# A new order in the front and a rebuilt end in a two-layer attention kernel on eight cores

### Which function is being tuned?

```python
qkv = xs @ W_proj + b_proj                       # xs: (b, 1024, 128)
q, k, v = jnp.split(qkv.reshape(b, s, 8, 48), 3, axis=-1)
w = jax.nn.softmax(jnp.einsum('bshd,bthd->bsth', q, k) * SCALE, axis=2)
x = (jnp.einsum('bsth,bthd->bshd', w, v) @ W_out + b_out + xs)
...
qkv = conv1x1(x, w_qkv)
agg = conv_grouped(conv_depthwise5x5(qkv, w_dw), w_pw)
q, k = relu(...), relu(...)                      # of [qkv, agg], heads of 8
v = pad(v, one row of 1.0)
out = einsum('bhde,bhen->bhdn', einsum('bhdn,bhen->bhde', v, k), q)
out = out[:, :, :-1] / (out[:, :, -1:] + EPS)
return x + conv1x1(out, w_proj)
```

### What does the change do?

It rewrites the order of nearly all steps. In the front it puts five more `warm` products between the maxima, takes `qf` ahead of `kf`, `mx_rows.0` a little earlier and `beff` into slot 0. The end is built otherwise:

- `rden` and `aden` are two units each (half of the columns in each) instead of one.
- After `rvk` and `avk` VectorE takes out the key sums first and the key-value matrix after them; the numerators now wait for the matrix, not for the key sums.
- The product of `proj` with the raw half of the weights can be a step of its own (`raw_half`), which reserves its PSUM bank; for image 1 it stands ahead of `avk` and of `anum.1.1`.
- The last 512 columns of image 1 are projected, added and stored as two pieces of 256.

The orders of the 62 slots between are rewritten too and left out here.

```diff
--- before.py
+++ after.py
 SCHEDULE = """
 # Front.
-load_x.0 warm*7 kf.0.0 qf.0.0 fills.0 k.0.0 mx*3 load_bias mx*2 q.0.0 mx*5 load_x.1 mx w_qkv.0.0 load_rest k.0.1 mx
-load_stack.0.1.0 mx*3 load_stack.0.1.k kf.0.1 load_stack.0.0.k mx*4 v.1.0 mx*2 load_stack.0.0.0 mx*2 q.0.1 mx*3 v.0.0
-w_proj.0.0 mx*4 k.1.0 mx*3 v.1.1 mx*2 mxT.0.0 mx*2 k.1.1 mx q.1.0 mx*2 q.1.1 beff.0.0 mx_rows.0 mx v.0.1
+warm*5 load_x.0 fills.0 warm*2 load_bias qf.0.0 kf.0.0 k.0.0 mx*5 q.0.0 warm mx*3 warm mx*3 load_x.1 w_qkv.0.0
+load_rest k.0.1 mx load_stack.0.1.0 mx*2 kf.0.1 load_stack.0.1.k mx*5 v.1.0 load_stack.0.0.k mx load_stack.0.0.0 mx*3
+q.0.1 mx*3 mx_rows.0 mx w_proj.0.0 v.0.0 mx*4 k.1.0 mx*2 warm mx*2 v.1.1 mx warm mx mxT.0.0 k.1.1 mx*2 fills.1 q.1.0
+mx warm q.1.1 mx v.0.1
 # Slot 0.
-scores fills.1 mx*2 scores
+scores mx beff.0.0 scores mx
 # Slot 1.
-scores mx*2 scores
+scores mx scores mx
...
 # Behind all attention.
-dve.1.0.2 den.1.4 o_copy.9 osum.1.5 pool.1.0.0 o_wide.9 pool.1.1.0 pool.1.0.2 load_conv.3 den.1.5 dve.1.0.1 anm.0.1
-wout.1.2 dve.1.1.0 anm.0.0 dve.1.0.0*2 dve.1.1.0 dve.1.0.0 dve.1.1.0 pool.1.0.2 qkv.1.2 pool.1.2.0 anm.0.3 clear
-dve.1.0.0 dve.1.2.0 dve.1.1.0 dve.1.2.0 anm.0.2 lift.1.3 pool.1.1.0 lift.1.7 dve.1.0.0 lift.1.5 lift.1.6 dve.1.2.0
-dve.1.1.0 conv.1.8 store.0.1 dve.1.0.0 lift.1.0 pool.1.1.0 pool.1.1.2 pool.1.1.1 lift.1.2 dve.1.0.0 dve.1.1.0
-conv.1.10 dve.1.2.0 dve.1.0.1 dve.1.1.0 lift.1.4 pool.1.0.0 dve.1.1.0 lift.1.1 avk.0.0 dve.1.1.1 pool.1.0.0 qkv.1.8
-dve.1.0.0 dve.1.0.1 pool.1.0.2 aq.0.1 aq.0.0 pool.1.1.0 dve.1.2.0 dve.1.0.1 pool.1.2.0 pool.1.1.0 conv.1.16 aden.0.0
-dve.1.0.0 dve.1.1.0 pool.1.2.0 l_wide.0.1 dve.1.2.0*2 pool.1.1.0 anum.0.1 anum.0.0 adiv.0.0 store.0.0 dve.1.1.0
-dve.1.1.1 dve.1.2.0 adiv.0.1 dve.1.2.0 pool.1.1.0 pool.1.0.0 rnm.1.2 dve.1.1.0 rnm.1.1 dve.1.2.0 rnm.1.0 rnm.1.3
-qkv.1.5 pool.1.1.1 rvk.1.0 pool.1.1.2 dve.1.2.2 store.1.0 dve.1.1.2 dve.1.2.0 proj.0.1 dve.1.1.0 rden.1.0 pool.1.2.0*2
-dve.1.0.0 rnum.1.0 pool.1.2.0 dve.1.1.2 l_wide.1.0 dve.1.2.2 pool.1.1.0 dve.1.2.0*2 store.1.1 rnum.1.1 pool.1.1.0
-pool.1.2.2 conv.1.14 dve.1.2.0 dve.1.2.1 pool.1.2.0 dve.1.2.1 rdiv.1.1 dve.1.2.2 proj.0.0 pool.1.2.1 rdiv.1.0
-pool.1.2.1 anm.1.1 pool.1.2.0*2 aq.1.0 dve.1.2.0 anm.1.0 anm.1.2 pool.1.2.0 anm.1.3 avk.1.0 aq.1.1 anum.1.0 aden.1.0
-l_wide.1.1 anum.1.1 adiv.1.0 adiv.1.1 proj.1.0 proj.1.1
+o_wide.8 den.1.4 o_copy.9 osum.1.5 dve.1.1.0 o_wide.9 anm.0.1 dve.1.0.0 den.1.5 dve.1.1.0 wout.1.2 dve.1.1.0 dve.1.0.0
+pool.1.0.2 dve.1.1.0 anm.0.0 clear qkv.1.2 dve.1.1.0 dve.0.1.0 anm.0.3 dve.1.2.0 dve.1.0.0 anm.0.2 dve.1.0.0
+pool.1.1.0 dve.1.0.0 lift.1.6 dve.1.1.0 pool.1.0.0 lift.1.5 dve.1.2.0 lift.1.0 pool.1.0.0 load_conv.3 dve.1.1.0
+pool.1.1.0 dve.1.2.0 lift.1.7 conv.1.10 pool.1.0.1 dve.1.1.0 conv.1.8 pool.1.2.0 lift.1.3 dve.1.1.1 lift.1.4
+pool.1.2.0 pool.1.0.2 lift.1.1 pool.1.0.2 pool.1.1.2 lift.1.2 store.0.1 qkv.1.8 dve.1.1.0 dve.1.0.0*2 avk.0.0
+pool.1.1.2 dve.1.2.0 dve.1.1.0*2 aq.0.1 aq.0.0 pool.1.1.1 dve.1.2.0 conv.1.16 store.0.0 dve.1.1.0 aden.0.0 aden.0.1
+dve.1.0.0 pool.1.1.0 pool.1.2.0*2 l_wide.0.1 anum.0.0 anum.0.1 dve.1.2.0 dve.1.1.0 adiv.0.0 pool.1.1.1 dve.1.1.0
+pool.1.0.1 qkv.1.5 adiv.0.1 dve.1.0.0 dve.1.2.0 rnm.1.1 pool.1.1.2 rnm.1.0 dve.1.2.0 rnm.1.2 dve.1.2.2 rnm.1.3
+store.1.0 dve.1.2.0 pool.1.2.0 dve.1.1.1 rvk.1.0 dve.1.1.2 proj.0.1 pool.1.2.0 dve.1.2.2 dve.1.1.0 dve.1.0.1
+pool.1.0.0 dve.1.2.0 rden.1.0 rden.1.1 pool.1.2.0 dve.1.2.0 l_wide.1.0 dve.1.1.0 dve.1.2.0 conv.1.14 pool.1.2.0
+rnum.1.0 dve.1.2.1*3 dve.1.1.0 dve.1.2.2 rnum.1.1 store.1.1 store.1.2 proj.0.0 pool.1.2.0 dve.1.2.2 rdiv.1.1
+pool.1.1.0 pool.1.2.1 dve.1.2.0 pool.1.2.0 rdiv.1.0 anm.1.0 dve.1.2.0 anm.1.1 aq.1.0 anm.1.2 dve.1.2.0 anm.1.3
+raw_half.1.2 raw_half.1.1 avk.1.0 aq.1.1 anum.1.0 aden.1.0 aden.1.1 raw_half.1.0 l_wide.1.1 anum.1.1 adiv.1.0 adiv.1.1
+proj.1.0 proj.1.1 proj.1.2
 """
 
-OTHER_STEPS = ("fills", "load_bias", "clear", "padding", "load_x", "load_rest", "load_conv_w", "load_stack", "load_conv", "pw_full", "conv_w", "mx_rows", "o_copy",
+OTHER_STEPS = ("fills", "raw_half", "load_bias", "clear", "padding", "load_x", "load_rest", "load_conv_w", "load_stack", "load_conv", "pw_full", "conv_w", "mx_rows", "o_copy",
                "o_wide", "l_wide", "store")
 
 
@@ -390,7 +393,8 @@
         main = next(n for n, x in enumerate(PLAN) if x[0] == "scores")
         tail = max(n for n, x in enumerate(PLAN) if x[0] == "weigh")
         first_weigh = next(n for n, x in enumerate(PLAN) if x[0] == "weigh")
-        last, used, held = {}, {}, {}
+        last, used, held, reserved = {}, {}, {}, {}
+        self.early = set()
         self.mx_on = {}
         turn = last_unit = 0
 
@@ -414,6 +418,8 @@
                 names = ["misc"]
                 if at < main:
                     names = FRONT_BANKS + FRONT_MX_BANKS
+                if at > tail:
+                    names = [name for name in TAIL_BANKS if name not in reserved.values()]
                 name = min(names, key=lambda x: held.get(x, -1))
                 self.bank[step], self.bank_wait[step] = name, last.get(name)
             if kind in ("unit", "warm"):
@@ -435,16 +441,30 @@
                 held[name] = at
                 if name != "misc" and (at < first_weigh or name in ("mx0", "mx1")):
                     self.mx_on[name] = n + 1
+            if kind == "raw_half":
+
+                key = ("proj", *step[1:])
+                while TAIL_BANKS[turn % len(TAIL_BANKS)] in reserved.values():
+                    turn += 1
+                reserved[key] = TAIL_BANKS[turn % len(TAIL_BANKS)]
+                turn += 1
+                self.bank[key], self.bank_wait[key] = reserved[key], last.get(reserved[key])
+                self.early.add(key)
             if kind == "unit":
                 key = step[1:]
                 names = FRONT_BANKS if at < main else TAIL_BANKS if at > tail else ["misc"]
-                name = names[turn % len(names)]
-                turn += 1
+                while names[turn % len(names)] in reserved.values():
+                    turn += 1
+                name = reserved.pop(key, None)
+                if name is None:
+                    name = names[turn % len(names)]
+                    turn += 1
                 engine = "act" if on_act(key) else "dve"
                 totals[engine] += 1
                 self.unit[key] = len(self.unit)
                 self.freed[key] = totals[engine]
-                self.bank[key], self.bank_wait[key] = name, last.get(name)
+                self.bank[key] = name
+                self.bank_wait.setdefault(key, last.get(name))
                 last[name] = (engine + "_freed", totals[engine])
                 held[name] = at
 
@@ -455,6 +475,7 @@
 MX_ON_ST = max(COUNT.mx_on.get(name, 0) for name in ("st2", "st3"))
 MX_ON_O = COUNT.mx_on["o"]
 WEIGHT_DMAS = {"front": 1, "mid": 3, "rest": 2 * CT + HEADS + 1}
+STORES = 2 * HALVES + 1
 BIAS_DMAS = {"k": QUADS, "q": QUADS, "v": 1}
 IDENT_STEPS = 2
 
@@ -480,6 +501,13 @@
 
 def half(n):
     return slice(n * HALF, n * HALF + HALF)
+
+
+def proj_columns(b, i):
+
+    if b and i:
+        return slice(HALF + (i - 1) * 256, HALF + i * 256)
+    return half(i)
 
 
 def tile(n):
@@ -614,6 +642,7 @@
         mx_rows_loaded = [sem(f"mx_rows_loaded{i}") for i in range(2)]
         st_full, pv_done = sem("st_full"), sem("pv_done")
         dve_taps, product_ready, pool_adds = sem("dve_taps"), sem("product_ready"), sem("pool_adds")
+        k_sum_ready = sem("k_sum_ready")
         k_sums_ready, l_rden_ready = sem("k_sums_ready"), sem("l_rden_ready")
         o_wide_ready, l_wide_ready = sem("o_wide_ready"), sem("l_wide_ready")
         stack_cleared = sem("stack_cleared")
@@ -815,8 +844,9 @@
                 elif kind == "store":
                     _, b, i = step
                     wait_unit_free(sp, "proj", b, i)
-                    sp.dma_start(out[b][:, half(i)], x_sb[:, b, half(i)]).then_inc(out_stored, 16)
-            sp.wait_ge(out_stored, 16 * HALVES * BATCH)
+                    sp.dma_start(out[b][:, proj_columns(b, i)], x_sb[:, b, proj_columns(b, i)]).then_inc(
+                        out_stored, 16)
+            sp.wait_ge(out_stored, 16 * STORES)
 
         @block.gpsimd
         def _(pool):
@@ -1026,14 +1056,16 @@
                 if name[1:] == "den":
 
                     pe.wait_ge(k_sums_ready, rows_of_side(b, side) + 1)
-                    for j in range(HALVES if side else len(CHUNKS[b])):
-                        wait_unit_free(pe, *(("aq", b, j) if side else ("qkv", b, j)))
-                    for n in range(KT):
+                    if side:
+                        wait_unit_free(pe, "aq", b, i)
+                    else:
+                        wait_unit_free(pe, "qkv", b, chunk_of(b, half(i).stop - 1))
+                    for n in range(i * KT // HALVES, (i + 1) * KT // HALVES):
                         ins = pe.matmul(to[:, n * LH:n * LH + LH], q_act[side][:, tile(n)], k_sums[side][:, :],
```

(167 more changed lines are left out.)

6 lines of the change are left out of this document (3 added, 3 removed).

### Where does the old version spend its time?

How to read it: one execution, slowest core, us unless ns; L and a number is a source line. 1 busy time by engine, 2 the same in 40 slices (tenths; PEclk the granted TensorE clock), 3 DMA queues, 4 the chain that set the end, 5 groups by cost and what they waited for, 6 DMA issues and landing times.

```text
span 352.0 us, 6458 instructions; the slowest of 8 cores (337.3 to 352.0 us)
## 1 busy us (share of the span) xinstructions
PE 336.0 (95%) x2289; PEld 154.6 (44%) x2289; DVE 294.2 (84%) x514; ACT 233.3 (66%) x357; POOL 144.9 (41%) x135
## 2 busy tenths in 40 slices
PE   6999987999989999999999999999999989999995
PEld 2424442223323343323345343444555557568572
DVE  7845589999988898999998889887997979999933
ACT  3222256657755786998886869879998665665741
POOL 3631359300300011364426238764424446566730
PEclk9655599999999999999999999999999999999999
DMA  6229507000740001001042005100540032000001
GB/s 151 49 75 126 70 23 113 2 3 7 126 52 2 0 10 41 0 11 37 0 115 77 10 12 117 28 0 1 129 111 4 2 75 61 3 2 17 17 30 60
DMA packets 16320, 15.55 MB, mean 44 GB/s; under 512 B 6640, under 2 KB 12704, under 8 KB 16288
## 3 DMA queue, kind: packets, MB, share of 16 engines
q1 hardware_dynamic: 15864, 15.14, 21.2%
q10 hardware_dynamic: 424, 0.00, 0.1%
HBM read 1.76 MB, written 1.05 MB: 8 GB/s over the span
## 4 chain that ended last, share of the span: by engine, by line
PE 69%; DVE 14%; SPq 7%; DMA 3%; ACT 3%; issue 3%; ACTq 1%; DVEq 0%
PE o_ps L1135 14%; PE st L1119 11%; PE mxs L1096 9%; PE misc L998 5%; DVE dw L1424 5%; DVE mx_half L1395 5%; PE mxs L1088 3%; SPq L771 3%; PE misc L966 3%; PE st L1088 2%; SPq L742 2%; DMA q_stack<-mx_part 2%; PE st L905 2%; DMA bq<-in_L_conv_b_proj 1%; PE misc L981 1%
## 5 line engine op out<-in xcount | busy, mean ns | idle before, releaser
L889 POOL TENSOR_TENSOR dw<-dw,dw_product 128x448 f32<-128x448 f32 (+3 forms) x91 | 105.8, 1173 | 138.7 <-ACT dw_product L1267 106.6
L1395 DVE TENSOR_REDUCE mx_half<-mxs 128x1 f32<-128x512 f32 x201 | 131.6, 682 | 20.5 <-PE mxs L1096 10.0
L1220 ACT ACTIVATE probs<-st 128x1024 f32<-128x1024 f32 x86 | 85.8, 1025 | 33.4 <-PE st L1119 32.7
L1424 DVE SCALAR_TENSOR_TENSOR dw<-padded,w_dw_sb,dw 128x448 f32<-128x448 f32 (+3 forms) x109 | 79.3, 761 | 1.8 <-POOL dw L889 1.4
L1119 PE MATMUL st<-q_stack,k_stack 99*128 99x512 bf16 (+1 forms) x320 | 74.5, 337 | 3.6 <-DMA q_stack<-mx_part 1.8
L1096 PE MATMUL mxs<-k_stack,q_stack 96*128 96x512 bf16 x187 | 66.3, 384 | 0.8 <-DVE mx_half L1395 0.6
L1267 ACT ACTIVATE dw_product<-padded,w_dw_sb 128x448 f32<-128x448 f32 (+3 forms) x91 | 57.3, 656 | 2.2 <-POOL dw L889 2.2
L1135 PE MATMUL o_ps<-probs,v_sb 128*32 128x512 f32 (+1 forms) x432 | 45.6, 514 | 0.2 <-ACT probs L1220 0.2
L1119 PEld LDWEIGHTS st<-q_stack,k_stack 99*128 99x128 bf16 x320 | 29.5, 98 | 32.7 <-issue 8.4
L1096 PEld LDWEIGHTS mxs<-k_stack,q_stack 96*128 96x128 bf16 x187 | 17.5, 97 | 49.6 <-DVE mx_half L1395 31.2
L1220 ACT ACTIVATE l_raw<-st 128x1024 f32<-128x1024 f32 x21 | 21.5, 1024 | 7.3 <-PE st L1119 7.1
(11 more groups left out here) (216 smaller groups left out, 430.7 us busy)
## 6 DMA issues: line engine op xcount, KB each, us to landing
q_stack<-dw SPq DMA_DIRECT2D x48, 64.0 KB, 2.6
k_stack<-dw SPq DMA_DIRECT2D x24, 128.0 KB, 5.0
k_stack<-padded SPq DMA_DIRECT2D x32, 81.0 KB, 2.1
k_stack<-padded SPq DMA_DIRECT2D x16, 126.0 KB, 2.4
k_stack<-padded SPq DMA_DIRECT2D x16, 72.0 KB, 2.1
x_all<-in_x SPq DMA_DIRECT2D x4, 256.0 KB, 4.1
out<-x_all SPq DMA_DIRECT2D x4, 256.0 KB, 2.0
q_stack<-mx_part SPq DMA_DIRECT2D x18, 4.0 KB
```

Of the source, the lines that this page charges most:

```text
L889: pool.tensor_tensor(acc, acc, dw_product[:, adds % PRODUCTS, 0:n], ALU.add).then_inc(pool_adds, 1)
L1220: act.activation(probs_of(s, i), st[:, heads, :], ACT.Exp, scale=SCALE).then_inc(probs_ready, 1)
L1395: dve.tensor_reduce(mx_half[:, g % 2, at, kh:kh + 1], banks[COUNT.bank[step]], AX.X, ALU.max).then_inc(mx_taken, 1)
L1424: ins = dve.scalar_tensor_tensor(out=acc, in0=taps_of(b, c, t, tap), scalar=w, in1=acc, op0=ALU.mult, op1=ALU.add)
```

### How long did it take before?

| | before |
|---|---|
| time, median of 3 runs | 354.75 us (350.25 to 355.55) |
| the profiled execution's own time | 353.7 us |
| its span, slowest core | 352.0 us |
| spans of the eight cores | 337.3 to 352.0 us |
| mean granted TensorE clock of the cores | 0.952 to 1.000 |
| busy: TensorE, VectorE, ScalarE, GpSimd | 95%, 84%, 66%, 41% of the span |

### What happened to the run time?

The kernel now needs 2.7% less time.

The changed kernel took 353.88 us (median of 12 executions, 342.52 to 406.03) and the kernel before 354.15 us (median of 12, 350.25 to 357.02). The medians are the same; the spread is not. The ratio is 0.973, with a 95% interval of 0.968 to 0.978: it is formed from fast executions alone, and in the changed kernel those are the four low ones. So it says how far a low execution lies under the kernel before, not what a typical execution gains.

The account below looks back on a forecast made before the run. It took TensorE's clock in the front and a serial chain of TensorE and divisions at the end as bounds: 354.75 less 1.75 us for the end gives 353.0, less 3.5 for the front 349.5 us, range 339 to 356 us.

Parts of the forecast that it names:

- the 14.7 us that decide: Front: gap between the core at full clock (337.3 us) and the slowest at 0.952 (352.0 us), which sets the time.
- a gap in TensorE's work at 8 us: Front: TensorE busy only 0.25 us of the microsecond from 8 us on; nothing new before the first maxima, so causes stay.
- rarely on all eight: Front: five new fillers may keep the clock up or bring it back sooner on some cores, rarely on all eight.
- the partial case: Front: fillers help the clock on some cores only; weighed most, 3.5 us taken off, giving 349.5 us.
- Full clock on every core: Front: best case, no core loses clock, so the time is about 337 us.
- The late fall: Slower case: the new slots make one more core drop late, costing 4 us over 353 us, so 357 us.
- The 1.75 us at full clock: End: raw products off the last path 1.0 us, earlier reciprocals about 0.4 us, halved last addition 0.35 us.
- The last addition's half: End: the last addition, 0.69 us, halves, worth 0.35 us.
- The order in the slots: Slots between front and end: reordering moves no total of work, so it was given nothing.

### Why was the prediction right and wrong?

It gave 349.5 us, 5.25 us or 1.5% under the time before, in a range of 339 to 356 us. The median of twelve executions came out at 353.88 us, 0.3 us under the kernel before, and the ratio at 0.973, which is 2.7% or 9.6 us. The first is almost nothing of what was forecast, the second nearly twice it. Both lie within the range, but 349.5 us describes neither.

The main cause of the measured outcome is that in 4 of the 12 executions no core kept its TensorE clock at half for long in the front, and what makes such a stretch rare in the changed kernel is, by these runs, its five additional filler products. Without them the otherwise unchanged new kernel took 349.95 to 370.02 us in 12 executions (ratio 0.997, 0.988 to 1.005); with them 4 of 12 lay at 342.5 to 346.7 us. A long stretch begins at 11 to 18 us and lasts 20 to 38 us; 41% of the cores had one without the fillers (38 of 92), 15% with five (20 of 136), 2% with ten (1 of 42). Such a core ends 12 to 15 us late (349.4 and 352.0 against 337.3 us in the kernel before), and the metric is the slowest of eight. Five against ten was measured on one chip (10 of 44 against 1 of 42; the chance p of such a difference by luck is 0.007). None against five was not: the nearest pair on one chip is the new front with its five fillers in the kernel before, 10 of 40, against the changed kernel without them, 38 of 92 (p = 0.08).

- **The place was right.** The prediction named the half clock in the front of single cores as the 14.7 us that decide, and the fillers as what acts on it. It also said that a gap in TensorE's work at 8 us stands ahead of the fall and keeps its causes. In ten traces all 20 cores that fell between 11 and 18 us had been idle for 0.52 us or more between 2 and 10 us, and the two of the changed kernel's profile that fell (cores 4 and 5) were busy for only 0.28 and 0.47 us of the microsecond from 5 us on.
- **The step that failed is the weighing:** "rarely on all eight", then "I weigh the partial case most and take 3.5 us off for the front". As long as one core of eight still has the long stretch, the slowest core is as late as before, and sparing the others gains nothing. The twelve executions therefore fall into two heaps (beside the one at 406 us), 342.5 to 346.7 and 353.2 to 356.6 us, and 349.5 us lies between them, where not one of the twelve lay. In place of the 3.5 us the runs showed some 10 us (7.5 to 11.6) off the 354.15 us of before in four of twelve executions, and about nothing in the others. What the fillers change is how many executions are in each heap: 4 low ones of 12, and 5 of 18 with six more on a second chip, against 1 of 40 of the kernel before.
- **Full clock on every core was not reached.** For it 337 us were expected. The best execution was 342.5 us, its slowest core 340.8 us. In the profiled execution the cores at a mean clock of about 0.99 had one stretch of 6.8 us at half clock each, at 41 or at 177 us, and ended at 338.8 to 340.5 us, against 335.6 us at full clock. In none of the twelve executions were all eight cores at full clock.
- **The late fall was under-priced.** It stood at 4 us. In the kernel before with five fillers two cores that had 0.81 from 307 us on ended at 344.4 and 344.7 us, and two of the same execution that had not at 338.3 and 338.6 us, each of the four with one stretch of 3.4 us at half clock besides: about 6 us. In the profiled execution of the changed kernel two cores at 0.81 from 311 us on, with two short stretches at half clock besides, were 9.4 us late and set the time.
- **The 1.75 us at full clock came out right as a sum and wrong in its terms.** 337.3 became 335.6 us, but 1.3 of the 1.7 us came from the reordered slots, which I had given nothing. The chain from `avk` to the last addition became 1.54 us shorter, near the 1.75 us counted, but the stretch from the last scores to `avk` became 1.13 us longer, where TensorE had been busy for 51.2 of 52.8 us already and now has two raw products more (0.87 us). That these products account for most of the 1.13 us is argued from their length, no run took them out. The last addition's half was hardly won: the three additions stand back to back (1.35 us), and from the end of the last product to the end of the last addition it is still 0.53 us, after 0.71 us. The right sum is luck. Its split rests on one core of each kernel: over all cores at full clock the kernel before took 337.9 us, with the new front alone 337.0 us, and the changed kernel with the old front 336.5 us, which gives slots and end the same 1.4 us but the front 0.9 instead of 0.2 us.
- **"The order in the slots moves no total of work, so I give it nothing"** missed by 1.3 us. The total did stay (TensorE busy for 225.24, then 225.29 us); its idle time in the slots fell from 5.6 to 4.1 us.

The Trainium skill, "TensorE: Matmul & The Clock Gate", section "What's actually happening", says that the array's clock is set by a monitor of how busy TensorE has been, and that activity releases the throttle. The order 38 of 92, 20 of 136, 1 of 42 agrees with that in direction. A full busy column of the profile does not show that the throttle is released: at 36 to 40 us a core was busy for 4.00 of 4.00 us and stayed at 0.50.

Open: whether five fillers in the new order make long cores rarer than the kernel before has them. By cores 20 of 136 against 39 of 176 leaves p = 0.11, and on the second chip it was 10 of 44 against 14 of 67; by executions 5 low ones of 18 against 1 of 40 give p = 0.009, but the times of the 40 include many with cores below a clock of 0.93, which cannot be low. What is shown is the comparison within the changed kernel. The new order without fillers may make the long stretch more frequent: 38 of 92 cores, against 25 of 109 in the kernel before (p = 0.006), but against 16 of 56 in the changed kernel with the old front (p = 0.16). Whether fillers prevent the fall or end it sooner, which of them count, and why a fall lasts 3 us on one core and 31 us on another, is open too.

### What carries over to other kernels?

Where several cores run the same program and the slowest is timed, look at the clock of every core before pricing a single instruction: one core at half clock in the front cost 12 to 15 us, and all that was rebuilt in the end gave 0.2 us net at full clock. A change that acts on a chance needs a forecast with two heaps and their shares, and an experiment that counts cores, on one chip, not one that compares medians. Work taken off the last chain is won only if the engine it moves to has room there; between the last scores and `avk`, where two raw products of 0.87 us were added, 1.13 us of the 1.54 us gained were lost again.

### What did the runs show of the hardware?

The granted clock took a third value. In the profiled execution of the variant with the two early fillers only, core 2 had 0.81 from 10.6 us, 0.50 for 20.5 us from 15 us, and then 0.81 again until 171 us; core 1 of the same die had no 0.81:

```profile
15.00:35.00 20.00, 20.00 (x58) 8.50 (x58) 11.37 (x22) 3.99 (x9) 5.96 (x7) 0.50 0.68 99
36.00:100.00 64.00, 62.27 (x286) 20.28 (x278) 52.81 (x93) 36.94 (x49) 21.66 (x15) 0.81 0.26 31
100.00:170.00 70.00, 70.00 (x319) 23.30 (x318) 53.08 (x92) 48.28 (x62) 14.75 (x13) 0.81 0.13 27
```

```profile
100.00:170.00 70.00, 69.90 (x367) 25.32 (x365) 60.99 (x107) 60.44 (x85) 28.36 (x25) 1.00 0.10 25
```

Core 2 ended at 363.1 us and core 1 at 338.6 us. In the changed kernel cores 4 and 5 had 0.81 from 311 us while 6 and 7 of the same die stayed at 1.00 (granted clock of core 6 from 312 to 330 us 1.00, mean clock of core 7 1.000). The Trainium skill, "TensorE: Matmul & The Clock Gate", section "Seeing it yourself", tells of a peak-current limiter that takes a whole die to 13/16 once three of its cores run dense products. The value agrees with these rows (13/16 is 0.8125); that the whole die takes part does not: on these dies it was two cores of four, and the measurement decides. In all three traces that have this value it stood on neighbouring cores together: 4 and 5; 2 and 3; 0 and 1 with 4 and 5 (the kernel before with five fillers).
